# Latent attention inside an eight-layer kernel: groups of three key tiles with the value products one group behind, instead of halves of six tiles with two tiles ahead

## The chip, the cores and the metric

The kernel is one launch on one core of a Trainium2 chip. The metric is the device time of a whole execution in microseconds. Engines are named as the profile does: PE is TensorE's matmul side, PEld its weight loads, DVE VectorE, ACT ScalarE, POOL GpSimd, SP the engine that issues the DMAs.

## The reference, cut to what matters

The program is a stack of four cross-attention and four feed-forward layers over `x` of 16 x 56 x 256 (16 batches, 56 queries), with a context of 16 x 1500 x 64. The change touches the two latent attentions, layers 1 and 2. With the projection matrices already folded into the queries `q` (16 heads, 64 numbers each) and into the output matrix, each computes, for each batch:

```
keys   = rope(ctx)                  # 1500 x 64, another rotation for the values
scores = q @ keys.T                 # 16 heads * 56 queries = 896 rows, 1500 keys
attn   = softmax(scores)            # over the 1500 keys
out    = attn @ rope(ctx)           # 896 x 64, then folded back to 256 columns
x      = x + tanh(gate) * out
```

## The kernel before, in words

`latent_attention` runs 16 batches (`B`) in a row, and twice in the program. The 1500 keys of a batch are 12 tiles (`KT`) of 125 (`KP`). The 896 (head, query) rows are two halves of 448, one in partitions 0 to 63 of the query tile and one in 64 to 127.

For each tile PE makes the scores transposed (125 keys by 896): three pairs of 64-row products (high keys with high queries L1799, low keys L1802, low queries L1805), the two of a pair on the two row halves of the array. They go to one of two buffers of `psS`. In tiles 0 and 1 of a batch a fourth pair (L1810) subtracts the row maxima; later tiles open on what is left in the buffer's accumulation. ACT takes the exponential of each tile (L1886) into one of the buffers `w`. The value product (`attend`, L1821) is 14 small products per tile, 28 records each in the trace, which accumulate over the 12 tiles in `psO`. DVE then divides by the sum (`normalise`, L1932 and L1935), PE transposes the result back (`turn_output`, L1829 and L1831), and ACT copies it over the queries in `q` (`take_output`, L1881).

The row maxima have to be known before a batch begins. They come one batch ahead: 21 more products (`score_for_max`, L1771, `NX` = 21, 500 columns each) fill three PSUM banks `psW` in turn, and DVE reduces each with one instruction (`maximum`, L1909). Product `x` may start once the reduction of product `x - 3` is done. When all 21 are reduced DVE joins them (L1917), PE transposes them (`turn_maxima`, L1787) and DVE spreads them into `qM` (`take_maxima`, L1926). The transposes of output and maxima borrow bank 0 of `psW`.

POOL and SP prepare the keys of a pair of batches and the values of each batch. In an odd batch POOL makes the low keys (L1139, L1140), after which SP may load the columns of the pair after (L1063), and POOL rotates them (L1116, L1121). In the following even batch ACT rounds them (`whole_keys`, L1166). At the end of an even batch ACT makes the high keys (`high_keys`, L1171 and L1172), for which the low keys of the next batch wait.

The order on PE is written out by hand. A batch has two halves of six tiles. The first two tiles of a half are scored ahead, in the middle of the value products of the half before, with two maxima products behind each (`two_ahead`, `BETWEEN`); the other four are scored in a row with 2, 1, 2 and 2 or 1 maxima products behind them (`AFTER`). Four value products follow, then the next two tiles ahead, then two value products. `UNREAD` = 8 buffers `w` hold the exponentials. `turn_maxima` for the next batch stands between two pairs of value products.

## Time and profile before

| what | value |
|---|---|
| median of 3 runs (lowest, highest) | 1507.26 us (1506.54, 1507.4) |
| profiled execution, its span | 1505.62 us, 1503.8 us |
| PE busy | 1428.9 us, 95% |
| PEld busy | 1112.1 us, 74% |
| DVE busy | 876.4 us, 58% |
| ACT busy | 677.6 us, 45% |
| POOL busy | 664.5 us, 44% |
| L1909 maxima reductions on DVE, x630 | 385.4 us, 672 ns each |
| L1886 exponentials on ACT, x384 | 342.0 us, 918 ns each |
| L1821 value products on PE, x10752 | 348.3 us |
| L1771 maxima products on PE, x630 | 175.6 us |
| L1799, L1805, L1802 score products on PE, x768 each | 166.5, 146.3, 145.8 us |
| L1935 divisions on DVE, x32 | 20.0 us, 624 ns each |
| L1881 output copies on ACT, x32 | 17.1 us, 533 ns each |

The counts hold both attentions: 384 exponentials are 2 x 16 x 12. The busy time of PE is a union of overlapping records, so the sums of lines say little of the pace. The steps from the start of one group of records to the start of the next tell more.

### The profile page before, as it was taken

To read this page: it belongs to the slowest core of one execution; us is meant where nothing else is said; L and a number is where in the kernel's file an instruction comes from. 1 tells how busy PE (TensorE), PEld (TensorE's weight loads), DVE (VectorE), ACT (ScalarE), POOL (GpSimd) and SP (SyncE) were. 2 spreads that over 40 slices of the span, in tenths; PEclk is the share of its full clock that TensorE was granted. 3 is DMA by queue.
4 is the path that set the end of the run, shared out by engine and by line. 5 is a ranking of instruction groups with operands and counts; after the bars stand their busy time and mean duration, and the time that the engine had idled before them with its cause. 6 is when DMAs were issued, how large, how long until landed. Compare 5 with 4: busy or idle time off the path is not lost. (4 is left out here: it accounts for less than half of the span.)

```text
span 1503.8 us, 41448 instructions
## 1 busy us (share of the span) xinstructions
PE 1428.9 (95%) x18048; PEld 1112.1 (74%) x18060; DVE 876.4 (58%) x1634; ACT 677.6 (45%) x1005; POOL 664.5 (44%) x480
## 2 busy tenths in 40 slices
PE   7899899999999998889998999999999999888998
PEld 4584688888888876676666888888888779755566
DVE  6953666676767627876557666666665163486112
ACT  4544454555555434552114555555554334355221
POOL 1207666475756100734965755666561036121001
PEclk9999999999999999999998999999999999999999
DMA  7244244533553023024031454244530120163202
GB/s 169 92 114 107 76 111 110 127 85 92 117 122 97 8 99 94 34 79 114 21 83 47 110 122 108 68 102 105 124 73 8 64 68 0 49 268 122 72 25 67
DMA packets 56868, 133.64 MB, mean 89 GB/s; under 512 B 17276, under 2 KB 34236, under 8 KB 55952
## 3 DMA queue, kind: packets, MB, share of 16 engines
q1 hardware_dynamic: 55920, 129.15, 33.0%
q8 instruction: 144, 2.36, 0.7%
q0 software_dynamic: 768, 1.84, 0.4%
q14 instruction: 36, 0.29, 0.1%
HBM read 87.54 MB, written 5.51 MB: 62 GB/s over the span
## 5 line engine op out<-in xcount | busy, mean ns | idle before, releaser
L1909 DVE TENSOR_REDUCE latent_parts<-latent_psW 128x1 f32<-128x500 f32 x630 | 385.4, 672 | 203.8 <-PE latent_psW L1771 198.8
L1886 ACT ACTIVATE latent_w<-latent_psS 125x896 f32<-125x896 f32 x384 | 342.0, 918 | 282.4 <-PE latent_psS L1805 148.1
L1821 PEld LDWEIGHTS latent_psO<-latent_val,latent_w 125*64 125x64 f32 x10752 | 326.5, 138 | 36.9 <-issue 23.3
L1821 PE MATMUL latent_psO<-latent_val,latent_w 125*64 125x65 f32 x10752 | 348.3, 223 | 0.0
L1771 PE MATMUL latent_psW<-latent_keys,latent_qh 64*128 64x500 f32 x630 | 175.6, 406 | 0.0
L1116 POOL TENSOR_TENSOR latent_rawT<-latent_rawT,latent_ropeT 128x1000 f32<-128x1000 f32 x48 | 110.3, 2326 | 136.3 <-DMA latent_rawT<-in_ctx_cols 102.6
L1799 PE MATMUL latent_psS<-latent_qh,latent_keys 64*125 64x448 f32 x768 | 166.5, 418 | 2.2 <-ACT latent_w L1886 1.6
L1805 PE MATMUL latent_psS<-latent_ql,latent_keys 64*125 64x448 f32 x768 | 146.3, 364 | 0.2 <-issue 0.2
L1802 PE MATMUL latent_psS<-latent_qh,latent_keys 64*125 64x448 f32 x768 | 145.8, 365 | 0.0
L1771 PEld LDWEIGHTS latent_psW<-latent_keys,latent_qh 64*128 64x128 f32 x630 | 92.2, 185 | 30.8 <-DVE latent_parts L1909 20.2
L1799 PEld LDWEIGHTS latent_psS<-latent_qh,latent_keys 64*125 64x125 f32 x768 | 74.6, 182 | 41.1 <-ACT latent_w L1886 25.4
L1018 POOL TENSOR_TENSOR latent_ql<-latent_q,latent_qh 128x448 fp32r<-128x448 f32 x32 | 36.7, 1146 | 153.9 <-PE latent_psS L1805 150.7
L1805 PEld LDWEIGHTS latent_psS<-latent_ql,latent_keys 64*125 64x125 f32 x768 | 75.9, 183 | 6.0
L1802 PEld LDWEIGHTS latent_psS<-latent_qh,latent_keys 64*125 64x125 f32 x768 | 75.8, 184 | 4.3 <-issue 0.9
L1619 POOL TENSOR_TENSOR q_u_roped<-q_u_roped 128x448 f32<-128x448 f32 x48 | 54.1, 1148 | 56.2 <-DVE q_u_roped L1609 55.9
L1609 DVE TENSOR_TENSOR q_u_roped<-q_ps_g,q_rope 128x448 f32<-128x448 f32 x96 | 53.2, 617 | 43.2 <-PE q_ps_g L1534 21.7
L1148 POOL TENSOR_TENSOR latent_turned_half<-latent_raw,latent_rope 125x384 f32<-125x384 f32 x64 | 63.1, 1010 | 4.0 <-DMA latent_raw<-in_ctx 4.0
L1157 POOL TENSOR_TENSOR latent_val<-latent_raw,latent_turned_half 125x768 f32<-125x768 f32 x32 | 58.9, 1842 | 11.2 <-PE latent_psO L1821 6.7
L1881 ACT COPY latent_q<-latent_psW 128x448 f32<-128x448 f32 x32 | 17.1, 533 | 99.4 <-PE latent_psW L1831 99.4
L1997 PE MATMUL out_ps<-latent_fold,latent_q 128*112 128x256 f32 x256 | 59.1, 388 | 1.8 <-PEq L1707 1.8
L1153 POOL TENSOR_TENSOR latent_raw<-latent_raw,latent_rope 125x768 f32<-125x768 f32 x32 | 58.8, 1838 | 2.4
L1926 DVE TENSOR_TENSOR latent_qM<-latent_psW,latent_mask 32x512 fp32r<-32x512 f32 x64 | 43.5, 680 | 28.0 <-PE latent_psW L1787 27.0
(438 smaller groups left out, 2373.3 us busy)
## 6 DMA issues: line engine op xcount, KB each, us to landing
latent_keys<-latent_keys SPq DMA_DIRECT2D x96, 375.0 KB, 4.9
latent_rawT<-in_ctx_cols SPq DMA_DIRECT2D x32, 375.0 KB, 7.2
latent_rawT<-in_ctx_cols SPq DMA_DIRECT2D x64, 187.5 KB, 7.3
latent_raw<-in_ctx SPq DMA_DIRECT2D x32, 375.0 KB
experts_wgu<-in_L_gu SPq DMA_DIRECT2D x8, 1024.0 KB, 15.1
ffn_wdn<-in_L_dn SPq DMA_DIRECT2D x8, 512.0 KB, 8.3
latent_lanes<-in_L_lanes SPq DMA_DIRECT2D x32, 96.0 KB, 3.5
latent_ropeT<-in_rope_kT SPq DMA_DIRECT2D x4, 750.0 KB, 10.5
```

The lines of the kernel that those rows point to most:

```text
L1116: pool.tensor_tensor(x[:, :, at], x[:, :, at], self.ropeT[:, :, at], ALU.mult).then_inc(self.product, 1)
L1148: last = pool.tensor_tensor(self.turned_half[:, :, lo:lo + 32], self.raw[b % 2][:, :, hi:hi + 32], self.rope[:, 1, :, lo:lo + 32], ALU.mult)
L1153: pool.tensor_tensor(self.raw[b % 2][:, :, :], self.raw[b % 2][:, :, :], self.rope[:, 0, :, :], ALU.mult).then_inc(self.roped, 1)
L1157: pool.tensor_tensor(self.val[b % 2][:, :, 0:DC], self.raw[b % 2][:, :, :], self.turned_half[:, :, :], ALU.add).then_inc(self.val_ready, 1)
L1771: pe.matmul(psW[:, x % 3, 0:THIRD], n.max_queries(b, r, j), n.of_row(n.WHOLE, b, r)[:, n.part(m)], start=True, stop=True, tile_position=(6 ...
L1799: pe.matmul(to(r), n.of_row(n.HIGH, b, r)[:, at], rows(n.own(b), r), start=opens, stop=False, tile_position=(64 * r, 0), skip_group_check= ...
L1802: pe.matmul(to(r), n.of_row(n.LOW, b, r)[:, at], rows(n.own(b), r), start=False, stop=False, tile_position=(64 * r, 0), skip_group_check=True)
L1805: last = pe.matmul(to(r), n.of_row(n.HIGH, b, r)[:, at], rows(ql[b % 2], r), start=False, stop=not opens, tile_position=(64 * r, 0), skip_ ...
L1821: last = pe.matmul(sums[r:r + 64, c, :], w[(b * KT + t) % UNREAD][:, queries_of(c, r):queries_of(c, r) + 64], val[b % 2][:, t, :], start=( ...
L1886: act.activation(w[(b * KT + t) % UNREAD][:, :].rearrange("p (h n) -> p h n", h=2), psS[0:KP, t % 2, :, 0:GH], ACT.Exp).then_inc(exp_done, 1)
L1909: dve.tensor_reduce(parts[:, m, j:j + 1], psW[:, x % 3, 0:THIRD], X, ALU.max).then_inc(max_ready, 1)
L1997: last = pe.matmul(ps[0:TP, t % 2, 0:C], q[:, j, t * TP:(t + 1) * TP], fold[:, j, :], start=(j == 0), stop=(j == HP - 1))
```

## The change

The two halves of a batch become four groups of three tiles. PE scores group k of a batch and then makes the value products of group k - 1 (of group 3 of the batch before, for k = 0). The maxima products are placed by `UNITS`: one number ahead of each of the three tiles and one behind the last. So 2, 1, 2, 1 in group 0; 0, 2, 2, 1 in group 1; 2, 1, 2, 1 in group 2; 2, 0, 1, 1 in group 3, which already belong to the batch after the next. There are 6 buffers `w`, not 8. `turn_output` comes ahead of group 2 and `turn_maxima` ahead of group 3, both through bank 2. The third maxima product of group 3 waits until DVE has read the transposed maxima (`row_ready`), and the third of group 2 until ACT has read the transposed output (`out_taken`). ACT's high queries and `whole_keys` move from behind tile 5 to behind tile 2. SP's `load_rows` moves behind `store_whole` and `store_edges`. `av_done` counts each tile and not every second.

On PE, the stretch around `turn_maxima` in the first batch of the first attention. `psS` are scores, `psW` maxima, `psO` value products, and a number behind a `w` names its buffer. Before:

```order
L1821 MATMUL latent_psO<-latent_val_55_1378,latent_w_74_1880 64x65 x14
L1821 MATMUL latent_psO<-latent_val_55_1378,latent_w_75_1881 64x65 x14
L1787 MATMUL latent_psW<-all_ident,latent_mx_1377 32x128
L1821 MATMUL latent_psO<-latent_val_55_1378,latent_w_1874 64x65 x14
L1821 MATMUL latent_psO<-latent_val_55_1378,latent_w_1875 64x65 x14
L1799 MATMUL latent_psS<-latent_qh_66_1870,latent_keys_50_1373 125x448 x2
L1802 MATMUL latent_psS<-latent_qh_66_1870,latent_keys_59_1383 125x448 x2
L1805 MATMUL latent_psS<-latent_ql_68_1872,latent_keys_50_1373 125x448 x2
L1810 MATMUL latent_psS<-latent_qM_69_1873,latent_ones_1376 125x448 x2
L1771 MATMUL latent_psW<-latent_keys_62_1866,latent_qh_67_1871 128x500 x2
```

The transpose of the maxima (L1787) stood inside the value products, and the next thing that PE made with bank 0 came after two more tiles of them. Now:

```order
L1820 MATMUL latent_psO<-latent_val_55_1378,latent_w_73_1879 64x65 x14
L1786 MATMUL latent_psW<-all_ident,latent_mx_1377 32x128
L1770 MATMUL latent_psW<-latent_keys_62_1866,latent_qh_67_1871 128x500 x2
L1798 MATMUL latent_psS<-latent_qh_1381,latent_keys_50_1373 125x448 x2
L1801 MATMUL latent_psS<-latent_qh_1381,latent_keys_59_1383 125x448 x2
L1804 MATMUL latent_psS<-latent_ql_52_1375,latent_keys_50_1373 125x448 x2
L1798 MATMUL latent_psS<-latent_qh_1381,latent_keys_50_1373 125x448 x2
L1801 MATMUL latent_psS<-latent_qh_1381,latent_keys_59_1383 125x448 x2
L1804 MATMUL latent_psS<-latent_ql_52_1375,latent_keys_50_1373 125x448 x2
L1770 MATMUL latent_psW<-latent_keys_62_1866,latent_qh_67_1871 128x500
```

The transpose stands at the head of group 3, two maxima products and two tiles of scores ahead of the lone product that uses its bank.

On ACT, an even batch: the exponentials (ACTIVATE), the high queries (L1014), the whole keys (L1166) and the output copy. Before:

```order
L1886 ACTIVATE latent_w_70_1876<-latent_psS 125x896
L1886 ACTIVATE latent_w_71_1877<-latent_psS 125x896
L1886 ACTIVATE latent_w_72_1878<-latent_psS 125x896
L1886 ACTIVATE latent_w_73_1879<-latent_psS 125x896
L1014 CAST latent_qh_66_1870<-latent_q 128x448
L1166 CAST latent_keys_50_1373<-latent_rawT_1077 128x1500
L1881 COPY latent_q<-latent_psW 128x8x56
```

Now:

```order
L1888 ACTIVATE latent_w_70_1876<-latent_psS 125x896
L1014 CAST latent_qh_66_1870<-latent_q 128x448
L1166 CAST latent_keys_50_1373<-latent_rawT_1077 128x1500
L1888 ACTIVATE latent_w_71_1877<-latent_psS 125x896
L1888 ACTIVATE latent_w_72_1878<-latent_psS 125x896
L1888 ACTIVATE latent_w_73_1879<-latent_psS 125x896
L1883 COPY latent_q<-latent_psW 128x8x56
```

The two casts moved three exponentials forward; the output copy stayed where it was.

```diff
-    ROUND = KT // 2
-    AHEAD = 2
-    UNREAD = ROUND + AHEAD
-    AFTER = ((2, 1, 2, 2), (2, 1, 2, 1))
-    BETWEEN = ((2, 2), (2, 2))
-    OUT, TURN = 1, 3
+    GROUP = 3
+    GROUPS = KT // GROUP
+    UNREAD = 2 * GROUP
+    UNITS = ((2, 1, 2, 1), (0, 2, 2, 1), (2, 1, 2, 1), (2, 0, 1, 1))
+    OUT_BANK, MAX_BANK = 2, 2
...
                     if b + 2 < B:
-                        n.load_rows(sp, b + 2)
                         if b % 2 == 0 and p < NPAIR:
                             n.store_whole(sp, p)
                         n.store_edges(sp, b + 2)
+                        n.load_rows(sp, b + 2)
...
-                        if turned and x % 3 == 0:
-                            pe.wait_ge(out_taken, turned)
+                        if given and x % 3 == OUT_BANK:
+                            pe.wait_ge(out_taken, given)
+                        if turned and x % 3 == MAX_BANK:
+                            pe.wait_ge(row_ready, turned)
                         score_for_max(b, x)
                         made += 1
...
+                def score_group(b, k, given=0, turned=0):
+                    for i in range(GROUP):
+                        some_maxima(UNITS[k][i], given, turned)
+                        scores(b, k * GROUP + i)
+                    some_maxima(UNITS[k][GROUP], given, turned)
...
                 turn_maxima(0)
-                two_ahead(0, 0)
+                some_maxima(sum(UNITS[-1]), 0, 2)
                 for b in range(B):
-                    for half in range(2):
...
+                    for k in range(GROUPS):
+                        given, turned = b if k == 2 else 0, 2 * b + 4 if k == GROUPS - 1 and b + 1 < B else 0
+                        if turned:
+                            turn_maxima(b + 1)
+                        if given:
+                            wait_from(pe, max_ready, NX + made)
+                            turn_output(b - 1)
+                        score_group(b, k, given, turned)
+                        if k:
+                            attend_group(b, k - 1)
+                        elif b:
+                            attend_group(b - 1, GROUPS - 1)
+                attend_group(B - 1, GROUPS - 1)
                 turn_output(B - 1)
...
-                        if t == ROUND - 1:
+                        if t == GROUP - 1:
                             if b + 2 < B:
                                 n.high_queries(act, q, b + 2)
                             if b % 2 == 0 and p < NPAIR:
                                 n.whole_keys(act, p)
-                            if b:
-                                take_output(b - 1)
+                        if t == 2 * GROUP - 1 and b:
+                            take_output(b - 1)
...
+                for x in range(early):
+                    maximum(1, x)
                 for b in range(B):
                     ahead = b + 1 < B
                     if ahead:
-                        for x in range(early):
+                        for x in range(early, first):
                             maximum(b + 1, x)
                     if b:
                         normalise(b - 1)
                     if ahead:
-                        for x in range(early, NX):
+                        for x in range(first, NX):
                             maximum(b + 1, x)
                         maxima(b + 1)
                         take_maxima(b + 1)
+                    if b + 2 < B:
+                        for x in range(early):
+                            maximum(b + 2, x)
```

## Rows read from the trace of the kernel before

**Rows 1.** Waits, 200 to 540 us: who waited for whom, total us, times, longest.
```profile
PEld latent_psS L1799 <- ACT latent_w L1886: 10.7, 30, 0.8
...
PEld latent_psW L1771 <- DVE latent_parts L1909: 8.6, 26, 0.3
```

**Rows 2.** Timeline of PE, one batch: start us, us, engine line op, tiles, shapes, count.
```profile
343.04 0.55 PE L1829 MATMUL latent_psW<-all_ident,latent_osb 128*128 128x128 f32 x3
...
343.78 0.47 PE L1799 MATMUL latent_psS<-latent_qh,latent_keys 64*125 64x448 f32 x2
...
344.29 0.36 PE L1805 MATMUL latent_psS<-latent_ql,latent_keys 64*125 64x448 f32 x2
344.49 0.48 PE L1771 MATMUL latent_psW<-latent_keys,latent_qh 64*128 64x500 f32 x2
344.71 0.47 PE L1799 MATMUL latent_psS<-latent_qh,latent_keys 64*125 64x448 f32 x2
...
345.32 0.81 PE L1771 MATMUL latent_psW<-latent_keys,latent_qh 64*128 64x500 f32 x2
346.06 1.85 PE L1821 MATMUL latent_psO<-latent_val,latent_w 125*64 125x65 f32 x56
...
349.40 0.39 PE L1771 MATMUL latent_psW<-latent_keys,latent_qh 64*128 64x500 f32 x1
...
351.30 0.39 PE L1771 MATMUL latent_psW<-latent_keys,latent_qh 64*128 64x500 f32 x1
351.62 1.85 PE L1821 MATMUL latent_psO<-latent_val,latent_w 125*64 125x65 f32 x56
353.40 0.28 PE L1787 MATMUL latent_psW<-all_ident,latent_mx 128*32 128x128 f32 x1
353.62 1.85 PE L1821 MATMUL latent_psO<-latent_val,latent_w 125*64 125x65 f32 x56
...
367.30 0.55 PE L1829 MATMUL latent_psW<-all_ident,latent_osb 128*128 128x128 f32 x3
```

**Rows 3.** Timeline of PEld in that batch; in brackets the idle time before and who ended it.
```profile
349.74 0.18 PEld L1799 LDWEIGHTS latent_psS<-latent_qh,latent_keys 64*125 64x125 f32 x2 [0.35 <-ACT latent_w L1886]
```

**Rows 4.** Timeline of ACT: high keys of the pair, then exponentials, then whole keys.
```profile
328.08 0.39 ACT L1171 CAST latent_keys<-latent_rawT 128x250 fp32r<-128x250 f32 x1
...
344.70 1.86 ACT L1886 ACTIVATE latent_w<-latent_psS 125x896 f32<-125x896 f32 x2 [0.27 <-PE latent_psS L1805]
348.77 3.66 ACT L1886 ACTIVATE latent_w<-latent_psS 125x896 f32<-125x896 f32 x4 [2.21 <-PE latent_psS L1805]
...
364.60 1.45 ACT L1166 CAST latent_keys<-latent_rawT 128x1500 fp32r<-128x1500 f32 x1
```

**Rows 5.** Timeline of DVE in that batch: reductions, spread of the maxima, division.
```profile
344.91 2.44 DVE L1909 TENSOR_REDUCE latent_parts<-latent_psW 128x1 f32<-128x500 f32 x4 [4.00 <-PE latent_psW L1771]
...
353.73 1.39 DVE L1926 TENSOR_TENSOR latent_qM<-latent_psW,latent_mask 32x512 fp32r<-32x512 f32 x2 [0.79 <-PE latent_psW L1787]
...
359.80 0.21 DVE L1932 RECIPROCAL latent_rec<-latent_psO 128x7 f32<-128x7 f32 x1 [0.61 <-PE latent_psO L1821]
```

**Rows 6.** Timeline of POOL: the last of the rotation of the next pair's keys.
```profile
354.70 3.70 POOL L1121 TENSOR_TENSOR latent_rawT<-latent_rawT 128x500 f32<-128x500 f32 x3
```

**Rows 7.** Timeline of PE: ends of the first attention, first and fourteenth output turn.
```profile
161.10 0.42 PE L1787 MATMUL latent_psW<-all_ident,latent_mx 128*32 128x128 f32 x1
...
169.04 3.49 PE L1821 MATMUL latent_psO<-latent_val,latent_w 125*64 125x65 f32 x112
...
195.98 0.55 PE L1829 MATMUL latent_psW<-all_ident,latent_osb 128*128 128x128 f32 x3
...
512.73 0.55 PE L1829 MATMUL latent_psW<-all_ident,latent_osb 128*128 128x128 f32 x3
...
530.58 0.47 PE L1799 MATMUL latent_psS<-latent_qh,latent_keys 64*125 64x448 f32 x2 [0.40 <-ACT latent_w L1886]
...
549.16 0.55 PE L1829 MATMUL latent_psW<-all_ident,latent_osb 128*128 128x128 f32 x3 [0.96 <-DVE latent_osb L1935]
```

More of the change, by code:

```diff
@@ L1822, in attend @@
                                              start=(t == 0 and c == 0), stop=(t == KT - 1), tile_position=(0, r), skip_group_check=True)
[L1823 to L1824 removed]
+                    last.then_inc(av_done, 1)
                 def turn_output(b):
@@ L1944, in _ @@
                     dve.memset(lanes[0][:, 0:1], 0.0).then_inc(lanes_summed, 1)
-                early = sum(BETWEEN[0])
+                early = sum(UNITS[-1])
+                first = early + sum(UNITS[0])
                 dve.wait_ge(n.empty, 2)
```

44 lines of the change are left out of this document (13 added, 31 removed).

## The prediction

> **What bounds the kernel now.** I read the page's busy shares first: PE 95% of the span. Then the waits of a stretch of the first attention, to see what PE waits for there. Then the timeline of one batch, engine by engine, because PE's records overlap and only the steps between starts give its pace. The reader is to see in the waits that PE is held twice over, by exponentials (10.7 us, 30 times) and by reductions (8.6 us, 26 times) [rows 1], which is only 19 us in 340; the rest is work. So the change can win little per batch, and whatever it wins is multiplied by nearly 32 batches. A batch takes 24.26 us, 343.04 to 367.30 [rows 2]. The mean of 13 in a row is 24.37 us, (512.73 - 195.98)/13 [rows 7]: a few batches have hiccups of their own.
>
> **The prices.** All from [rows 2] unless said. A tile of scores .61 (344.71 to 345.32), and .71 just behind value products (343.78 to 344.49): the switch costs .10. A pair of maxima products .22 (344.49 to 344.71). From a lone one to value products .32 (351.30 to 351.62), which I split into .21 of work and .11 of switch. Value products of two tiles 1.78 (351.62 to 353.40), of four 3.42 (3.49 less the .07 by which such a record overlaps the next, as 1.85 against 1.78) [rows 7]: .82 a tile and .14 a block. Output turn .74 (343.04 to 343.78). Maxima turn .22 (353.40 to 353.62). The row products of tiles 0 and 1 add .20 each.
> Two rules of waiting. (a) A tile may begin when the exponential two tiles back is done: its last score pair starts at 344.29 and the exponential at 344.70 [rows 2, 4], so .41; four take 3.66, so .915 each [rows 4]; the first ends at 349.69 and the waiting tile's loads begin at 349.74 [rows 3, 4]. Sum 1.38 from the last pair's start, or .97 from the exponential's. (b) A maxima product starts .42 ahead of its reduction (344.49, 344.91) [rows 2, 5]; four reductions take 2.44, so .61 apart. The fourth product of the stretch at 344.49 must wait for the first reduction: value products begin at 346.06, so it began at 345.74, .83 after that reduction began. This is the .41 lost there (.74 against .33), and it recurs in the four-product stretches.
>
> **The change, group by group.** Time runs from the end of the value products ahead.
> Group 0 (2, 1, 2, 1): pair with switch .32, tile .81, lone .21, tile .81, pair .22, tile .61, lone with switch .32: 3.31. The third tile would begin at 2.37 and its exponential allows .93 + 1.38 = 2.31: free. Reductions: the fourth product comes at 2.15 and needs the first reduction, .42 + .83 = 1.25: free.
> Group 1 (0, 2, 2, 1): DVE divides first, .21 and .62 more and the gaps, about 1.0 after the value products end (359.80 is the first of the two [rows 5]; the second is L1935, 624 ns in the table of the profile); the first pair comes at .71, so its reduction is at 1.13. Tile .71, pair .22, tile .61, pair at 1.54; the fourth product needs 1.13 + .83 = 1.96 and so holds the third tile to about 2.1 (its exponential would allow .51 + 1.38 = 1.89). Then .61 and .32: 3.05.
> Group 2 (output turn, then 2, 1, 2, 1): .74, pair .22, tile .61, lone .21, tile .61, pair at 2.39, whose second product needs the second reduction, 1.16 + .61 + .83 = 2.60; third tile 2.81, done 3.42, lone and switch .32: 3.74. The lone product behind ACT's copy of the output is free: turn .74, start .11 later, .53 of copy, .06, ends 1.44, wanted at 1.57.
> Group 3 (maxima turn, then 2, 0, 1, 1): .22, pair .22, two tiles to 1.66. The lone product waits for DVE: the spread starts .33 after the turn and takes 1.39 [rows 5], so 1.72 and .16 more, 1.88. Its .2 is hidden: the third tile waits for the exponential until .44 + .41 + 1.38 = 2.23. Then .61 and .32: 3.16. This is a new wait; behind it on PE stands all the rest, so it counts in full, .35 over the unhindered 2.82.
> Value products 4 x (3 x .82 + .14) = 10.40; before, three blocks of two, one of four and one cut by the turn make 10.54.
> Sum 3.31 + 3.05 + 3.74 + 3.16 + 10.40 = 23.66, against 24.26: **.60 less per batch**. Four more lone products (7 against 3, at .21) for two fewer pairs (7 against 9, at .22) cost .40 of it; that is why the gain is not the 1.2 of the stalls.
> The ends. At the start PE first makes four maxima products, the third of them behind `row_ready`, and then six tiles without a value product between them. DVE then has 15 reductions ahead of the first value product, not 11, from about 163.1 (turn 161.10, start .5 later, 1.39) at .61 each: 163.1 + 11 x .61 + .83 is 170.6 for the last product, and with .32 and the third tile's wait 171.2. Before it was 169.04 [rows 7]: 2.2 later, with four products more done. From there: batch 0's remaining groups without an output turn, 2.60 + 3.00 + 2.60 + 3.16 + 2.60 = 14.0, to 185.2. Fourteen batches at 23.66, less .3 for the one whose group 3 makes no maxima: 330.9, to 516.1. In the last batch nothing fills the wait for exponentials (530.58 shows it: .40 idle [rows 7]): groups of 2.82, 2.62, 3.36 and 2.62, three blocks of 2.60 and one of 5.1 make 24.3, to 540.4, and .97 for division as before: 541.4 against 549.16, **7.8 less**. The hiccups that 24.37 holds over 24.26 (1.4 in the first attention) are not in my walk, so 6.4 there; the second attention has the same counts and, as I take it, half as many hiccups: 7. Both 13.4, and I take 13, since each rounding of a wait in the walk was to the short side.
>
> **What costs nothing.** Fewer `w` buffers: exponential t needs the value products of t - 6, and those of group k - 2 stand ahead of group k. DVE's order: 21 reductions are 12.8 of a batch's 23.7. SP's row load behind two stores: its values are wanted by POOL some 10 us later; if that cover went, PE would wait at group 1 for values. Whole keys: before, the rotation ended at 358.40 [rows 6] and ACT asked at 364.60 [rows 4], a cover of 6.2. Now ACT asks 4.75 into the even batch (third exponential 3.29 to 4.20, then .55 of high queries) and wants to be free at 5.91 + .51 + .41 = 6.83. The chain from high keys to rotated keys took 358.40 - 328.08 = 30.3. High keys now start 1.8 ahead of the odd batch, so the keys come at 28.5 in it, 4.8 in the even one: ACT waits .1 and is done at 6.3. A cover of .5 is left.
> More `av_done` increments: a step between maxima products, which all increment, is .22 a pair [rows 2], like the .20 of score pairs that don't, with 12% more columns. So nothing.
> The Trainium skill (TensorE: Matmul & The Clock Gate, The cost: per-tile semaphore tail) speaks against this edit: increments of neighbouring products serialize at about 26 ns each. The steps above don't show it. By the page, six more a batch would be .16 us, 5 us in all, and the sum 1499; by the rows it is 1494.
>
> **The time.** The profiled execution took 1505.6, its span 1503.8; the median is 1507.3, 1.7 above it. 1505.6 - 13 = 1492.6; by the median **1494**. Bounds: if every wait of the walk were free (group sums 12.4), 1.2 more a batch, 36 us: 1458, which the exponentials' pace excludes by .3 a group; if each group lost another .15 to waits (a bank or an exponential a little later), 32 x .6 = 19 and no gain: 1513. I take the walk, since the same prices give the old batch's pieces: the stretch of four tiles from 346.06 + 1.78 = 347.84 to 351.62 is 3.78 [rows 2], and 3.77 by these prices.
>
> **Rivals.**
> 1. *The waits only move.* The new groups lose another .1 to .15 each, to the lone products and the 1.38. For it: three of the four groups already end in a wait. Against: the prices reproduce the old pieces to .02. Time: half to all of the gain lost, 1500 to 1507; called no change from 1504.
> 2. *The keys are late (slower).* In each even batch but the first and last, ACT stands at the whole keys with three exponentials behind it. For it: a cover of .5 us where there were 6.2, behind a 30 us chain with DMAs in it. Against: the chain is anchored in the same ACT instruction, and took the same in the batches I looked at. There are 6 such batches an attention, 12 in all. It takes 13 us back when each is 1.1 late on PE, 1.6 late on POOL; 3 us late costs 12 x 2.5 = 30: 1524.
> 3. *Better than the walk.* If the hiccups go and rounding falls the other way, .2 a batch more: 1487.
>
> **How the numbers follow.** Forecast, 1490 to 1500: .60. Rival 3: .15. Rival 1: .15, half of it short of a visible gain. Rival 2: .10, some of it mild (1500 to 1504), .07 slower. A measurement of this kernel can tell some .2%, 3 us. Faster: .60 + .15 + .08 + .02 = .85; same .07; slower .08. The range that holds 8 in 10: 1485 to 1502.
>
> **What would show it.** Right: a steady batch of 23.6 to 23.7 from output turn to output turn; no stall behind two maxima pairs at the old place; short PEld waits on ACT at the third tile of groups 1 to 3; first value product near 171; first attention some 7 us shorter. Wrong: whole keys on ACT waiting for POOL in even batches and PE idle in group 1; value products of more than 2.6 per group; a batch over 24.1.

## The result: .45% slower, with a gap nobody had in the sum

The changed kernel took 1514.2 us (median of four, 1512.1 to 1516.7) against 1507.1 for the kernel before on the same chip: ratio 1.0045, 95% interval 1.0034 to 1.0057. The difference is small, under one per cent, but clear of the noise. The forecast was 1494, in a range of 1485 to 1502. The profiled execution took 1512.1, its span 1510.3 (before 1505.6 and 1503.8); the granted clock was .984 in both.

What I compare is the length of an attention, from its first maxima turn to its last output turn. It leaves out the rest of the program, where the same instructions took 252 to 258 us between the attentions from one profiled execution to another, with a few stretches of lower clock here and there.

| | before | after | forecast |
|---|---|---|---|
| first attention | 161.10 to 549.16: 388.06 | 161.32 to 554.17: 392.85 | -7.8 by the walk, -6.4 with 1.4 of hiccups |
| second attention | 803.89 to 1191.58: 387.69 | 806.42 to 1198.54: 392.12 | about -7 |
| undisturbed batch | 24.26 | 23.95 | 23.66 |
| maxima turn to first value product | 7.94 | 13.31 | 10.1 |
| maxima turn to first output turn | 34.88 | 39.09 | 35.7 |

The forecasts below the first two rows are those of the walk in the prediction: 171.2 - 161.1, and for the output turn 185.2 + 3.31 + 2.60 + 3.05 + 2.60 = 196.8, less 161.1.

So the steady batch did come down, by half of what was forecast, and the opening and something else took more than that back. First the steady batch, in the timeline of PE of the changed kernel (start, us, engine, line, tiles, shapes, count). L1827 and L1829 are the output turn, L1770 maxima products, L1798 to L1804 the scores, L1786 the maxima turn, L1820 value products.

```profile
322.20 0.55 PE L1827 MATMUL latent_psW<-all_ident,latent_osb 128*128 128x128 f32 x3
...
328.71 0.28 PE L1786 MATMUL latent_psW<-all_ident,latent_mx 128*32 128x128 f32 x1
328.92 0.49 PE L1770 MATMUL latent_psW<-latent_keys,latent_qh 64*128 64x500 f32 x2
329.25 0.37 PE L1798 MATMUL latent_psS<-latent_qh,latent_keys 64*125 64x448 f32 x2
...
330.48 0.48 PE L1770 MATMUL latent_psW<-latent_keys,latent_qh 64*128 64x500 f32 x1
331.05 0.47 PE L1798 MATMUL latent_psS<-latent_qh,latent_keys 64*125 64x448 f32 x2
...
331.76 0.39 PE L1770 MATMUL latent_psW<-latent_keys,latent_qh 64*128 64x500 f32 x1
332.08 2.67 PE L1820 MATMUL latent_psO<-latent_val,latent_w 125*64 125x65 f32 x84
334.68 0.49 PE L1770 MATMUL latent_psW<-latent_keys,latent_qh 64*128 64x500 f32 x2
...
346.15 0.55 PE L1827 MATMUL latent_psW<-all_ident,latent_osb 128*128 128x128 f32 x3
346.63 0.34 PE L1829 MATMUL latent_psW<-all_ident,latent_osb 128*64 128x64 f32 x4
346.89 0.50 PE L1770 MATMUL latent_psW<-latent_keys,latent_qh 64*128 64x500 f32 x2
347.23 0.37 PE L1798 MATMUL latent_psS<-latent_qh,latent_keys 64*125 64x448 f32 x2
```

A value block of three tiles takes 2.60 (332.08 to 334.68), as the sum had it. A batch is 23.95 (322.20 to 346.15), where before had 24.26 [rows 2]. A pair of maxima products behind a turn takes .33 to .34 (328.92 to 329.25, 346.89 to 347.23), not the .22 of [rows 2]: that pair stood behind a tile. The third tile takes .71 where it had to wait (331.05 to 331.76), not .61. The two waits of [rows 1] hardly fell, from 10.7 to 8.4 us and from 8.6 to 8.3 in the same stretch, and one for DVE's spread of the maxima came in (who waited for whom, total us, times, longest):

```profile
PEld latent_psS L1798 <- ACT latent_w L1888: 8.4, 22, 0.8
PEld latent_psW L1770 <- DVE latent_parts L1911: 8.3, 27, 0.3
PEld latent_psW L1770 <- DVE latent_qM L1928: 2.6, 12, 0.2
```

Then the batches that are not undisturbed. Every second batch of the first twelve takes 24.2 to 25.4 us, for instance 346.15 to 371.18. In PE's timeline there is a row in them with idle time that no semaphore of the profile explains:

```profile
206.82 0.57 PE L1820 MATMUL latent_psO<-latent_val,latent_w 125*64 125x65 f32 x13 [0.21 <-issue]
256.15 0.51 PE L1820 MATMUL latent_psO<-latent_val,latent_w 125*64 125x65 f32 x10 [1.16 <-issue]
353.48 0.34 PE L1820 MATMUL latent_psO<-latent_val,latent_w 125*64 125x65 f32 x4 [0.88 <-issue]
402.44 0.22 PE L1820 MATMUL latent_psO<-latent_val,latent_w 125*64 125x65 f32 x1 [0.75 <-issue]
451.41 0.50 PE L1770 MATMUL latent_psW<-latent_keys,latent_qh 64*128 64x500 f32 x2 [0.68 <-issue]
```

"issue" is idle time for which the profile finds no semaphore that PE could have waited for. The count in such a row is what is left of the value block of 84 when the gap ends: 13, 10, (7 near 304 us, where only a slightly long batch shows it), 4, 1, and then the block is over. The gap moves by 3 records every two batches. Two batches are 882 matmul records (336 of values, 72 of scores, 21 maxima products, 4 row products, 8 of turns, each batch); so the gap keeps a distance of 885 records in PE's instruction stream. The second attention has gaps too (six, .19 to .71). The batches with a gap exceed 23.95 by 4.85 us in all in the first attention and by 4.0 in the second. Before has two such rows, the hiccups of the prediction, whose two batches are 1.5 us longer together than 24.26:

```profile
201.84 0.36 PE L1799 MATMUL latent_psS<-latent_qh,latent_keys 64*125 64x448 f32 x1 [0.56 <-issue]
...
251.28 0.36 PE L1805 MATMUL latent_psS<-latent_ql,latent_keys 64*125 64x448 f32 x1 [0.18 <-issue]
```

Third, the opening, again PE's timeline of the changed kernel:

```profile
161.32 0.42 PE L1786 MATMUL latent_psW<-all_ident,latent_mx 128*32 128x128 f32 x1
161.67 0.79 PE L1770 MATMUL latent_psW<-latent_keys,latent_qh 64*128 64x500 f32 x2
163.28 0.49 PE L1770 MATMUL latent_psW<-latent_keys,latent_qh 64*128 64x500 f32 x1 [0.83 <-DVE latent_qM L1928]
...
166.89 0.94 PE L1798 MATMUL latent_psS<-latent_qh,latent_keys 64*125 64x448 f32 x2
167.26 0.94 PE L1801 MATMUL latent_psS<-latent_qh,latent_keys 64*125 64x448 f32 x2
...
173.60 0.47 PE L1798 MATMUL latent_psS<-latent_qh,latent_keys 64*125 64x448 f32 x2 [1.26 <-ACT latent_w L1888]
```

PE idles for DVE's spread (.83), and then makes its score pairs .37 apart (166.89 to 167.26) instead of .20. The granted clock says why: these are the windows 164 to 166, 166 to 168 and 168 to 170 us of the changed kernel (us, PE busy, PEclk, DMA share, GB/s),

```profile
164.00:166.00 2.00, 1.80 (x7) 0.95 0.04 13
166.00:168.00 2.00, 2.00 (x12) 0.50 0.00 0
168.00:170.00 2.00, 2.00 (x16) 0.70 0.00 0
```

and the same windows of the kernel before:

```profile
164.00:166.00 2.00, 1.96 (x17) 1.00 0.33 130
166.00:168.00 2.00, 2.00 (x18) 1.00 0.21 76
168.00:170.00 2.00, 2.00 (x40) 1.00 0.00 0
```

.50 is 1.2 GHz and 1.00 is 2.4 GHz. In both kernels PE came out of the lower level around 162 to 163; in the changed one it had gaps of .83 and .22 right then and fell back (.50 from 165.8 to 169.2). All eight traces whose first attention opens with the maxima products do one of two things: four fall back in this way, and four (experiments 5, 7, 8 and 9) come out of the lower level only at 169.6 to 171.0. In the six that open with scores (before, experiments 2, 4, 6, 11 and 12) the level rises 1.3 to 2.2 us after the turn and stays. In the second attention of the changed kernel there is no fall back; the level is .50 until 814.3, 7.9 us after the turn. At the end of the opening it waits 1.26 for ACT, which this timeline of ACT shows in between two exponentials:

```profile
170.82 0.56 ACT L1014 CAST latent_qh<-latent_q 128x448 fp32r<-128x448 f32 x1
171.28 1.45 ACT L1166 CAST latent_keys<-latent_rawT 128x1500 fp32r<-128x1500 f32 x1
```

In a steady batch value blocks stand around these casts; in the opening no value product stands between the six tiles.

### The profile page after: what moved, and what is told of

Read it like the earlier page. It is cut to its first block and busy times, and to the rows that moved or that the text cites. A ratio compares the mean times of both kernels' runs of the same rounds, so it can differ in the third digit from the quotient of the medians.

```text
span 1510.3 us, 41494 instructions
## 1 busy us (share of the span) xinstructions
PE 1422.1 (94%) x18060; PEld 1102.3 (73%) x18060; DVE 873.5 (58%) x1634; ACT 677.6 (45%) x1005; POOL 664.2 (44%) x480
## 3 DMA queue, kind: packets, MB, share of 16 engines
q8 instruction: 144, 2.36, 0.7%
## 5 line engine op out<-in xcount | busy, mean ns | idle before, releaser
L1820 PEld LDWEIGHTS latent_psO<-latent_val,latent_w 125*64 125x64 f32 x10752 | 325.0, 138 | 46.1 <-ACT latent_w L1888 40.0
L1820 PE MATMUL latent_psO<-latent_val,latent_w 125*64 125x65 f32 x10752 | 344.1, 223 | 5.6 <-issue 5.6
L1770 PE MATMUL latent_psW<-latent_keys,latent_qh 64*128 64x500 f32 x630 | 208.9, 436 | 2.7 <-DVE latent_qM L1928 1.6
L1798 PE MATMUL latent_psS<-latent_qh,latent_keys 64*125 64x448 f32 x768 | 179.2, 401 | 8.4 <-ACT latent_w L1888 6.3
L1804 PE MATMUL latent_psS<-latent_ql,latent_keys 64*125 64x448 f32 x768 | 162.4, 364 | 0.0
L1801 PE MATMUL latent_psS<-latent_qh,latent_keys 64*125 64x448 f32 x768 | 162.2, 365 | 0.0
L1770 PEld LDWEIGHTS latent_psW<-latent_keys,latent_qh 64*128 64x128 f32 x630 | 96.1, 186 | 41.8 <-DVE latent_parts L1911 20.5
L1798 PEld LDWEIGHTS latent_psS<-latent_qh,latent_keys 64*125 64x125 f32 x768 | 86.2, 183 | 34.5 <-ACT latent_w L1888 25.3
L1804 PEld LDWEIGHTS latent_psS<-latent_ql,latent_keys 64*125 64x125 f32 x768 | 89.3, 184 | 7.1
L1801 PEld LDWEIGHTS latent_psS<-latent_qh,latent_keys 64*125 64x125 f32 x768 | 89.2, 184 | 5.4
L1934 DVE RECIPROCAL latent_rec<-latent_psO 128x7 f32<-128x7 f32 x32 | 6.6, 206 | 102.8 <-PE latent_psO L1820 102.8
```

What stands on the lines that cost most here:

```text
L1770: pe.matmul(psW[:, x % 3, 0:THIRD], n.max_queries(b, r, j), n.of_row(n.WHOLE, b, r)[:, n.part(m)], start=True, stop=True, tile_position=(6 ...
L1798: pe.matmul(to(r), n.of_row(n.HIGH, b, r)[:, at], rows(n.own(b), r), start=opens, stop=False, tile_position=(64 * r, 0), skip_group_check= ...
L1801: pe.matmul(to(r), n.of_row(n.LOW, b, r)[:, at], rows(n.own(b), r), start=False, stop=False, tile_position=(64 * r, 0), skip_group_check=True)
L1804: last = pe.matmul(to(r), n.of_row(n.HIGH, b, r)[:, at], rows(ql[b % 2], r), start=False, stop=not opens, tile_position=(64 * r, 0), skip_ ...
L1820: last = pe.matmul(sums[r:r + 64, c, :], w[(b * KT + t) % UNREAD][:, queries_of(c, r):queries_of(c, r) + 64], val[b % 2][:, t, :], start=( ...
```

## The experiments

Twelve kernels. "Changed kernel" is the one of this case; each experiment starts from it unless it says otherwise. Two theories of the gaps: G, that PE's instructions come late at a fixed distance in its stream, so that the place where this falls decides what it costs (hidden where a record takes .1 to .2 us, exposed among value products at .03 each); and later D, that an instruction fetch is late because it stands behind the transfers that SP issues in every second batch. The rival for the whole loss was that the new groups wait longer.

### 1 and 2. The stream moved

```diff
+                    if t == 0:
+                        for _ in range(38):
+                            pe.matmul(ps[0:1, 0:1], g.ident[:, 0:1], g.ident[:, 0:1], start=True, stop=True)
```

at the very start of the program, far ahead of the first attention. Each such product is two records. The same edit with 20 of them in the kernel before.

> The changed kernel with 38 more one-column products (76 records) on PE at the very start, where it waits 1.8 us for DVE; they cost 0 to 3 us there. Theory G (PE's gaps without a releaser, 0.7 to 1.2 us in every second batch, come at a fixed distance in the instruction stream and hurt only where value products, at 30 ns a record, follow in a row; 76 records earlier they fall into scores): the gaps of value products go or shrink below 0.3 us in most batches, both attentions 6 to 9 us shorter together, total 1505 to 1510. Rival H (the gaps belong to a place in the batch, to a semaphore or a DMA there): gaps stay in the same tiles with the same number of records behind them, total 1512 to 1518.

Measured: 1508.2 us, ratio 1.0006 (.9996 to 1.0016), 6.0 below the changed kernel. Of the first thirteen steps between output turns all but one are 23.91 to 23.96; the first attention takes 389.1, the second 387.8. The one gap left is in PE's timeline at

```profile
445.18 1.04 PE L1823 MATMUL latent_psO<-latent_val,latent_w 125*64 125x65 f32 x29 [0.98 <-issue]
```

ten records after the block began (a row of x10 stands at 443.64), so with 74 left. That is the number theory G gives: 13 + 76 - 5 x 3 = 74. By the same count the place had 83, 80 and 77 records left near 300, 348 and 396 us, inside the value block too, and no gap shows there; so to stand among value products isn't enough.

> The kernel before with 20 more one-column products (40 records) at the very start. Theory G: its gaps, which now fall into scores and are hidden there but for the first two, move into the value products of tiles 4 and 5; a gap of 0.5 to 1.2 us in every second batch, total 1512 to 1518. Rival H: no new gap, total 1507 to 1509.

Measured: 1523.8, ratio 1.0117 (1.0096 to 1.0139): twenty tiny products made the *old* kernel 17 us slower. The first attention went from 388.1 to 400.6 us, the second from 387.7 to 392.7. PE's timeline:

```profile
203.14 1.38 PE L1824 MATMUL latent_psO<-latent_val,latent_w 125*64 125x65 f32 x39 [1.28 <-issue]
253.99 1.27 PE L1824 MATMUL latent_psO<-latent_val,latent_w 125*64 125x65 f32 x35 [1.98 <-issue]
304.73 2.00 PE L1824 MATMUL latent_psO<-latent_val,latent_w 125*64 125x65 f32 x31 [1.87 <-issue]
...
458.70 0.80 PE L1824 MATMUL latent_psO<-latent_val,latent_w 125*64 125x65 f32 x19 [1.35 <-issue]
```

More than I had expected (1512 to 1518). The kernel before happened to stand at nearly the best place, with the place of its gaps just behind a value block, among scores; so the comparison of the two kernels holds a piece of luck.

### 3 and 4. The opening

```diff
-                        if t == GROUP - 1:
+                        if t == (GROUP - 1 if b else 2 * GROUP - 1):
```

ACT's casts of batch 0 stand behind the sixth tile's exponential instead of the third's.

> The changed kernel, but in batch 0 alone ACT makes the high queries and the whole keys behind tile 5 and not behind tile 2. Theory A (the opening of each attention lacks the value products that cover the two casts elsewhere): the idle of 1.26 and 1.20 us ahead of the sixth tile's scores (173.6 and 818.8 us in the trace) goes, each attention 1.3 to 1.9 us shorter, total 1509 to 1511 against 1512 to 1517. Rival (the sixth tile waits for the reductions anyway): the start of the first value products moves by under 0.3 us, total unchanged.

Measured: 1513.9, ratio 1.0059 (1.0039 to 1.0079), no gain over 1514.2 and short of the 1509 to 1511 expected. But the wait of 1.26 went and the first value product came 11.63 after the turn instead of 13.31. The total didn't follow because the gaps grew: the one at 205.96 us with 13 left is now 1.11 where it was .21. In the first attention that leaves .8 of the 1.7 (392.0 against 392.9), in the second 2.4; the part between the attentions took 257.0 instead of 252.3 in this execution. In the opening the edit does its work; the total doesn't show it.

```diff
+                    if b == 0 and k == 0:
+                        for i in range(GROUP):
+                            scores(0, i)
+                            some_maxima(OPENING[i])
+                        return
...
-                some_maxima(sum(UNITS[-1]), 0, 2)
```

with `OPENING = (3, 3, 4)`: the opening's scores stand ahead of the maxima products, as before.

> The changed kernel, but the opening scores tiles 0, 1, 2 of batch 0 ahead of 3, 3 and 4 maxima products, instead of four maxima products behind the spread of the maxima and then two more ahead of tile 0. Theory A (PE idles 0.83 and then some behind the transposed maxima, and its clock falls to 1.2 GHz for the tiles after it): granted clock 1.00 from 164 us on as before the change, first value products near 170.5 to 171.5 and not 174.6, each attention 2 to 3 us shorter, total 1507 to 1511. Rival (the 15 reductions and the exponentials behind ACT's casts bound the opening): the first value products move by under 1 us.

Measured: 1508.8, ratio 1.0013 (1.0002 to 1.0024). First value product 10.43 after the turn, and the clock holds: its windows from 164 to 170 us stand at 1.00 each. That is 2.9 us earlier; in the second attention 10.72 instead of 13.41, 2.7. The edit changes the order and with it the idle time and the clock; no run separates what each of them gave. PE's waits fall on other instructions with this order, and the gaps have 12 and 9 left where 13 and 10 were.

### 5 and 6. The burst taken out

From the trace of the changed kernel, windows around the gap at 256.15 (columns as above):

```profile
249.50:251.00 1.50, 1.50 (x16) 1.00 1.04 228
251.00:252.50 1.50, 1.50 (x12) 1.00 1.03 204
252.50:254.00 1.50, 1.50 (x49) 1.00 0.76 140
254.00:255.50 1.50, 1.00 (x34) 1.00 0.34 129
255.50:257.00 1.50, 0.85 (x13) 1.00 0.26 100
```

From 240 to 252 us the DMA engines are full, and to 254 three quarters full (keys out and in, six loads of transposed rows, one of rows); this recurs every second batch. The gap follows its end. The queue that the page marks as instruction shows in the view of DMA queues asked window by window: a packet in 243 to 244, none from 244 to 253, one in 253 to 254:

```profile
q8 instruction: 1, 0.02, 7.5%
...
q8 instruction: 1, 0.02, 8.0%
```

Between 196 and 243 us a packet comes every 5 to 9 us. Hence theory D and this edit, on the changed kernel and on the kernel before with its 20 products:

```diff
-            sp.dma_start(self.rawT[..., v, :],
...
+            few = self.rawT.shape[2] if b < 4 else 96
+            sp.dma_start(self.rawT[..., v, 0:few],
...
```

Of the loads for batches 4 and later only 96 columns of 1500 move.

> The changed kernel; from the third pair of keys on, the loads of the transposed context rows (two stretches of three loads every second batch) move 96 of their columns and leave the rest out, so later keys are wrong. That takes most of the transfer burst out of every second batch and leaves PE's instructions as they are. In the changed kernel the queue marked as instruction lands a packet every 5.5 to 7 us, but 10.5 us apart across the burst (243.0, then 253.5), and the gap in the value products is at 256.15. Theory D (an instruction fetch is late because it stands behind the burst): the gaps at 256, 353, 402, 451 and those of the second attention go, the even batches come down from 24.4 to 25.4 to 23.95, first attention 392.85 to 388 to 389 us, second 392.1 to 388; 1505 to 1508. Theory G0 (the gap is a property of the instruction stream alone, without the transfers): gaps stay where they are, 1512 to 1516. A third, that the burst slows something else (POOL's or DVE's reads), would bring waits on ACT or DVE down too, below 23.9 a batch in both kinds of batches.

Measured: 1506.6, ratio .9991 (.9981 to 1.0001). No gap at all; every step 23.90 to 23.97; the instruction packets come at 243.2, 249.1 and 256.0. First attention 388.55, second 387.8. The intervals alone don't tell a late packet, though: this run without gaps has some of 9 to 10 us too, at other places of the batch. At this place it is 5.9 us, and 10.5 in the changed kernel.

> The kernel before with 20 one-column products at its start (1523.8 us, six gaps of 1.3 to 2.0 us in the first attention and six in the second) and the same loads cut to 96 columns, so later keys are wrong. Theory D: the gaps go, batches back to 24.26, 1506 to 1509. Theory G0: 1521 to 1525.

Measured: 1502.0, ratio .9969 (.9957 to .9982), 22 us less than with full loads. No gap, every step 24.19 to 24.26. PE's instructions are the same as in the run of 1523.8; only the transfers differ. So the gaps need both: the boundary in the stream at an exposed place, and the burst. D stands.

The traces show the wait itself too. PE's queue holds 36883 instructions in the changed kernel (weight loads, products and its sequencer's own), and 144 instruction packets came, 256 each. By the same count gaps in successive bursts are 1792 instructions apart, 7 x 256: 885 loads, 885 products and 22 others in the changed kernel, twice 886 and 20 in the kernel before. Counted on by 256, this gives every boundary of the stream. In all 51 gaps of the two kernels and of experiments 1 to 4 and 9, PE goes on 1.2 to 1.6 us after an instruction packet has ended. At the other boundaries in the changed kernel's first attention the packet had ended 2.2 to 7.9 us before PE came, but for one at 304.4 us (1.3), the slightly long batch; with the burst cut the least is 2.4. At the three places without a gap in experiment 1 it was 5.4.

Experiments 5 and 6 also give the comparison of the two orders without gaps: 1506.6 against 1502.0, the new order 4.6 us slower; by the first attentions 388.55 against 386.29, 2.3, and by the second 387.8 against 387.3, .5; the rest is outside the attentions. In the first attention, between the first and the fourteenth output turn, the new order is 3.8 us shorter (311.16 against 314.99), the way from the maxima turn to the first output turn is 4.9 longer (39.76 against 34.86; in the second attention 3.2), and the last two steps 1.2 (37.63 against 36.44).

### 7 and 8. Where the lone products stand

On the kernel of experiment 1 (1508.2, batch 23.94):

```diff
-    UNITS = ((2, 1, 2, 1), (0, 2, 2, 1), (2, 1, 2, 1), (2, 0, 1, 1))
+    UNITS = ((2, 1, 2, 1), (0, 2, 2, 1), (2, 1, 2, 1), (2, 0, 2, 0))
```

> The changed kernel with 38 one-column products at its start (the control, 1508.2, with a steady batch of 23.94) and the maxima products of group 3 placed 2, 0, 2, 0 instead of 2, 0, 1, 1: the last lone product stands as a pair with the one ahead of the third tile, where PE waits for an exponential. If a lone product behind the last tile costs its .21 in full and a second one in a pair only .01 to .1: group 3 from 3.37 to about 3.2, .15 to .2 less a batch, 30 batches: 4.5 to 6 us, 1502 to 1504. If the third tile's wait for the exponential is not what binds there (it waits for a bank), the product is paid for ahead of the tile: 1507 to 1509.

Measured: 1509.6, ratio 1.0015 (1.0006 to 1.0024); batch 24.08, .14 *more*. In group 3 (turn at 352.37), PE's timeline:

```profile
354.14 0.50 PE L1773 MATMUL latent_psW<-latent_keys,latent_qh 64*128 64x500 f32 x1
354.85 0.49 PE L1773 MATMUL latent_psW<-latent_keys,latent_qh 64*128 64x500 f32 x1 [0.21 <-DVE latent_parts L1914]
354.85 0.46 PE L1801 MATMUL latent_psS<-latent_qh,latent_keys 64*125 64x448 f32 x1
```

The second product of the pair waits for its bank and holds the third tile back to 2.48 after the turn (354.85), where it stood 2.34 in the changed kernel (328.71 to 331.05).

> As the run before it, and also groups 0 and 2 with 2, 1, 3, 0 instead of 2, 1, 2, 1: no product stands between the third tile and the value products. By the reductions' pace (.61 apart) the third product of the triple starts 2.2 to 2.6 into group 0 and 2.9 into group 2, just ahead of the third tile as it stands now; .1 less in each: 1496 to 1500. If the triple must wait longer for its bank than the third tile waits for its exponential, that wait is in front of three value blocks: no gain over group 3 alone, or 0.1 to 0.2 a batch worse, 1504 to 1509.

Measured: 1524.5, ratio 1.0104 (1.009 to 1.0117); batch 24.57, .63 more than 23.94. The triples wait in front of the third tile in the same way (353.44 in group 2, .19 idle and the rest lost in the step). My expectation was wrong in both: a lone product behind the last tile looked dear, at .21, and was the cheapest of the places tried.

### 9 and 10. The distance again, and a pause in the burst

19 products at the start of the changed kernel:

> The changed kernel with 19 one-column products at its start, so that everything on PE stands 38 matmul records later in the instruction stream. Theory D with a fixed distance in the stream: the gaps stand 38 records earlier in the value blocks than in the changed kernel, with 51, 48, 45, 42, 39 and 36 records left near 206, 255, 304, 353, 402 and 451 us, and 66, 63, 60, 57, 54 and 51 in the second attention. All lie well inside a block of 84, so all are exposed, as in the kernel before with 20 products (1.3 to 2.0 us each in the first attention): 1516 to 1524. Without a fixed distance (the gap belongs to a moment of the burst) the records left stay near those of the changed kernel, 1512 to 1516.

Measured: 1513.1, ratio 1.0043 (1.0029 to 1.0056). The places are those forecast, to the record; the number and the sizes are not. Of six gaps each, the first attention shows five (none at 42 left, near 352 us, where the packet had ended 2.8 us before), and the second one, at 51 left:

```profile
206.71 1.73 PE L1823 MATMUL latent_psO<-latent_val,latent_w 125*64 125x65 f32 x51 [1.09 <-issue]
255.24 1.62 PE L1823 MATMUL latent_psO<-latent_val,latent_w 125*64 125x65 f32 x48 [0.31 <-issue]
304.56 1.51 PE L1823 MATMUL latent_psO<-latent_val,latent_w 125*64 125x65 f32 x45 [1.13 <-issue]
...
401.71 1.38 PE L1823 MATMUL latent_psO<-latent_val,latent_w 125*64 125x65 f32 x39 [1.04 <-issue]
450.71 1.27 PE L1823 MATMUL latent_psO<-latent_val,latent_w 125*64 125x65 f32 x36 [0.80 <-issue]
```

The same with a pause of SP between the two halves of the column loads:

```diff
                             n.load_columns(sp, 2 * p + 2)
+                            sp.wait_ge(av_done, b * KT + GROUP)
                             n.load_columns(sp, 2 * p + 3)
```

> The run before it, and SP holds the second three of the six loads of transposed rows until the first group's value products of the batch are done (some 7 us later), so the burst of 240 to 254 us is cut in two. Theory D: a fetch that comes in the first half gets through in the pause; gaps shrink to a half or less, 1509 to 1515, batches with the loads 23.95 to 24.5. If a fetch is late behind any few microseconds of full queues, the gap only moves: as after_shift19. The price that it could have: POOL gets the rows 1 to 3 us later and the whole keys with them; then PE waits for ACT or DVE in group 1, 24.2 or more in every even batch, 1515 to 1520.

Measured: 1507.2, ratio 1.0 (.9989 to 1.0011), 5.9 below the run beside it. No gap; every step 23.90 to 23.96; first attention 387.8. SP's issue of the six loads takes 9.46 us instead of 5.08. The DMA share does *not* fall in between (1.03 and 1.02 in 244 to 248 and 248 to 252 us): I take it that what got shorter is what is queued ahead of the fetch. Its packets now come 7.5 us apart (245.2, 252.7) instead of 9.6 (242.9, 252.5), and have ended 2.7 to 3.0 us before PE comes to the six places, where the run beside it had 1.3 to 1.5 at its gaps. That it is the queue is read from these times; no run varied the queue alone. PE never waited for late keys; ACT did, .1 to .3 us in four batches, without a longer step.

### 11 and 12. Put together

> All mends of the changed kernel together: opening scores ahead of their maxima products (first value product 171.5 against 174.6), ACT's casts of batch 0 behind tile 5 (172.9), 40 one-column products at the start so that the boundary in the stream falls into no value block. By the parts: first value product 169.5 to 171, steady batch 23.94 throughout, first attention 385 to 386 us against 388.1 of the kernel before and 392.9 of the changed one, second the same: 1502 to 1505, 2 to 5 us below before (1507). If casts and opening share the same wait, first value product stays at 171.5: 1504 to 1507.

Measured: 1502.25, ratio .9967 (.9955 to .9978). Both attentions 385.2, no gap. The first value product comes 10.42 after the turn, as with the opening's order alone (10.43): behind that edit the casts' place gains nothing in the opening.

The opening's order, the casts and SP's pause, without added products:

> The changed kernel with the opening's order, ACT's casts of batch 0 behind tile 5, and SP's pause between the two halves of the column loads; no products added at the start. If the pause frees the fetch at any place of the boundary, as it did with 19 products added: no gap over .3 us, steady batch 23.94, first value product 10.4 us after the maxima turn (10.42 in combo40), first attention 385 to 386 us, 1501 to 1504, as combo40 (1502.3). If the pause only moved the fetch in its favour there: the gaps of the changed kernel at 12, 9, 6, 3 records left come back in part, 0.5 to 1 us each, 1504 to 1508.

Measured: 1502.1, ratio .996 (.9947 to .9974): faster than both kernels, .4% below the one before and .8% below the changed one. First attention 385.1, no gap; second 386.8, with one gap in its opening, where none over .3 us was expected:

```profile
826.18 0.49 PE L1772 MATMUL latent_psW<-latent_keys,latent_qh 64*128 64x500 f32 x2 [1.50 <-issue]
```

PE goes on there 1.1 us after an instruction packet has ended, but the gap doesn't stand at one of the boundaries counted above; its cause is open. Open too is how much of the .4% is the new order's. The kernel before with SP's pause wasn't run, and with its burst cut it took 1502.0 as well. By the attentions without gaps the new order is 1.1 and 2.1 us shorter (385.2 and 385.2 against 386.3 and 387.3).

## Why the prediction was wrong

The walk put the first attention's last output turn at 541.4; it came at 554.17, 12.8 later. Three misses add up to nearly that. Batch 0 ended at 200.41 - 2.60 - 2.92 - 2.60 - 3.35 = 188.9, not 185.2: 3.7. Steady batches: 14 x .29 = 4.1. Gaps: 4.85. Sum 12.65. Against the forecast, which carried 1.4 us of hiccups, it is 11.2, and the gaps are 3.45 of it.

**Steady batch: right direction, half the size.** Forecast .60 less, measured .31.

| | forecast | measured | what was mis-sized |
|---|---|---|---|
| group 0 | 3.31 | 3.35 | |
| group 1 | 3.05 | 2.92 | the fourth product was less late |
| group 2 | 3.74 | 3.91 | pair behind the output turn .33, third tile .72 |
| group 3 | 3.16 | 3.37 | pair behind the maxima turn .33, third tile at 2.34, not 2.23, and .71 |
| value products | 10.40 | 10.40 | |

The failed step is the price of a first record: I read the .71 of [rows 2] as a tile "just behind value products", but 343.78 stands behind the output turn. In the changed kernel the first work behind a turn or a wait costs about .1 more (.33 against .22 for a pair, .71 against .61 for a tile), as it does behind value products, and I charged it only there. The lone products that I called dear were not the trouble; experiments 7 and 8 show that pairing them is worse: the second of the pair waited for DVE's reduction (.21 idle at 354.85).

**The opening: the step "171.2" failed.** The first value product came at 174.63. The walk counted DVE's reductions and took PE's work at full clock. It left out that PE idles behind the maxima turn and falls back to 1.2 GHz (experiment 4 takes both away, and with them 2.9 us), and that ACT's casts stand in front of the last exponentials with no value block to cover them (experiment 3: 1.7 us). The two don't add up: with both edits the first value product comes when it comes with the opening's order alone, which I read (no run shows it alone) as the maxima products between the tiles covering the casts. The prediction looked for ACT's casts in the even batches, found a cover of .5, and didn't look at batch 0, where there was none.

**The hiccups: "not in my walk", 4.85 us in the first attention and 4.0 in the second.** I carried them over as 1.4 us of chance, and half of that in the second. They were the trace of a mechanism, with idle time put down to "issue" at 201.84 and 251.28, two batches apart, and their price depends on where in the order a boundary falls; a change that writes the order anew sets it anew. Shown: the place (two shifts, each to the record: 74 in experiment 1; 51, 48, 45, 39 and 36 in experiment 9), the need for the burst (experiments 5 and 6), and that PE goes on 1.2 to 1.6 us behind the end of an instruction packet, each time.

The Trainium skill (Runtime: NRT & Kernel Launch, Instruction fetch mechanics) says that PE's instruction buffer is refilled in blocks of 16 KiB, 256 instructions, by a DMA queue of the sequencer's own, and that this is mostly hidden. The trace agrees on the size: the instruction queue moved 144 packets and 2.36 MB, 16.4 KB each, for 36883 instructions; the gaps recur after seven such blocks. "Mostly hidden" holds in these traces for at least six boundaries in seven; at the seventh, in the burst, the kernel of experiment 2 lost 17 us.

**Rivals.** Rival 1, that the waits only move, was half right: .3 of the .6 a batch went, to first records and to waits that hardly fell (10.7 to 8.4 and 8.6 to 8.3 us, and 2.6 new). Rival 2, late whole keys, was not seen; PE waited for no keys in any run; with the pause of experiment 10 ACT did, by .1 to .3 us, and the steps stayed at 23.90 to 23.96. Rival 3 is out. The slower end came from none of them; 1513 stood only as the bound for .15 more in each group. The other bound doesn't follow from its own figures: group sums of 12.4 against 13.26 are .86 a batch and not 1.2, some 28 us and 1466, not 1458.

**The Trainium skill's rule on semaphore increments** (TensorE: Matmul & The Clock Gate, The cost: per-tile semaphore tail), by which six more increments a batch would cost 5 us: value blocks with three increments take 2.60, as the prices without any tail gave, so these runs don't show it.

**Signs named in advance.** "A steady batch of 23.6 to 23.7" failed (23.95); "value products of more than 2.6 per group" as a sign of trouble did not occur in undisturbed batches; "first value product near 171" failed (174.63), and so did "first attention some 7 us shorter" (4.8 longer); of the short waits on ACT at the third tile of groups 1 to 3, the batch from 322.20 shows the one of group 3 (.39 at 331.05); "a batch over 24.1" occurred in every second batch, which the prediction had named as what would make it wrong.

## What to carry to other kernels

Read every idle time marked "issue" on a dense engine before you change the order of its instructions: note its period and how far it stands from the next kind of work. If it has a constant distance in the stream, the change will move it, and two kernels are comparable only with that taken out (a few tiny instructions at the start, on both, show how much is luck; try more than one number of them). Then walk the opening with the same care as the steady loop: clock level, and every instruction that a steady batch covers and the first doesn't. And price a first record by what stands ahead of it, for every kind of neighbour.

## What the runs showed of the hardware that I had not expected

- Instructions of PE came late by .2 to 2.0 us where six loads and more kept the DMA engines full for some 12 us: the packet behind such a gap came 7.9 to 12.8 us after the one ahead of it, and PE went on 1.2 to 1.6 us after its end.
- What it costs goes by the place in the order: with 38 and 40 products at the start one gap and none, with 20 in the kernel before twelve of .3 to 2.0 us, all among value products (.03 a record). Among scores, maxima products and turns there were gaps of .2 to .8 at some places and none at others.
- Twenty one-column products at the start of a program, whose own time cannot be seen, changed it from 1507.0 to 1523.8 us; thirty-eight changed another from 1514.2 to 1508.2.
- Idle times of .83 and .22 us, just after PE had come up to 2.4 GHz (162.4), were followed by 1.2 GHz from 165.8 to 169.2; with the scores first the level held (experiment 4).
- Left open: what makes a packet in the burst later at one boundary than at the next, and so the size of a gap (.2 to 2.0 us) and whether there is one; and the gap of 1.50 in experiment 12.
